# Row counts by Sign steps, mending over 128 partitions, and a new order in stage two of a graph layer

## The chip, the cores and the metric

The kernel runs on 1 core of one Trainium2 chip. The metric is the device time of one execution in microseconds (us); lower is better. Engines are named as in the profile: PE is TensorE (its weight loads are PEld), DVE is VectorE, ACT is ScalarE, POOL is GpSimd, SP is SyncE.

## The reference

Two graph convolutions over 50000 nodes and 50000 edges, and a layer norm of the input plus their result. The edges come sorted by `dst`.

```
def _egnn_conv(x, src, dst, edge_attr, W_msg, W_edge, W_root, b):
    msg = x[src] @ W_msg + edge_attr @ W_edge
    agg = jax.ops.segment_max(msg, dst, num_segments=x.shape[0])
    agg = jnp.where(jnp.isneginf(agg), 0.0, agg)
    return agg + x @ W_root + b

c1 = leaky_relu(_egnn_conv(X, src, dst, edge_attr, W1_msg, W1_edge, W1_root, b1))
c2 = leaky_relu(_egnn_conv(c1, src, dst, edge_attr, W2_msg, W2_edge, W2_root, b2))
out = _layernorm(x + c2)
```

`x` is 50000 x 96, `edge_attr` 50000 x 32, all float32.

## The kernel before

Edges, and later nodes, are worked on in 98 groups of 512 (`GROUPS`, `GROUP`; 128 partitions of `U` = 4), the last one of 336. There are three stages, each a block in which every engine runs its own program: `each_group(body)` writes out `body(g)` for g = 0 to 97 on each engine, and semaphores tie the engines together. The order on an engine is thus the order in which its `body` is written, and an instruction that waits holds all that stand behind it on its engine. `g.back(n)` is the group n before g, `g.on(n)` the one n after.

Stage one (first block) computes the messages of the first convolution per edge. POOL gathers the rows `x[src]` with four indirect transfers a group into one of 8 buffers (`SLOTS`); PE transposes them (`arrive`), ACT copies them out (`features`), PE multiplies (`products`), and DVE takes a running maximum forward and backward along the sorted edges (`running_maximum`, `running_maximum_back`), so that every edge holds the maximum of its node. The result goes to DRAM (`near`), and the transposed features too (`src_side`). Beside this, groups 6 to 60 count how many edges each node has. `BATCH_AT` says in which groups a batch of 8 columns is counted: DVE makes one-hot rows (`rows_hot`, one comparison of 125 x 1024) and one-hot columns (`cols_hot`, eight comparisons of 125 x 392), and PE adds their outer products up in `hist`. After group 61 (`COUNTED` = 62) `finish_counts` turns the counts into positions by a prefix sum. From then on every group also does a lookup (`LOOKUP_A`, later `LOOKUP_B` in stage two): for the sources of 512 edges, the position of the last edge of that node, by products with one-hot tables (`hot_rows` on ACT, `pick_rows` in two halves on PE, `pick_columns` in two halves on DVE). These positions are the indices of stage two's gathers.

Stage two (second block) computes the messages of the second convolution. ACT writes a group's indices (`take_index`, three groups ahead), POOL gathers four times from `near`. PE's `arrive` adds the root product of the stored features and the transposes of the gathered rows in `pre`; ACT scales that (`scale_down`), DVE takes the larger of both (the leaky ReLU) into `feat`; PE's `products` waits for `feat` and makes the messages; DVE scans them forward and backward; PE's `go_back` transposes the result, ACT puts it beside the first convolution's (`put_rows`) and stores both (`both`). Ahead of group 62 DVE searches once where a group boundary cuts a node's run of edges (`find_cuts`).

Between the stages POOL mends these cuts: it gathers up to 97 rows of `both` (`patch_from`, `patch`) and scatters them to their places (`patch_to`), one after the other.

Stage three (third block) gathers both convolutions' maxima per node, in two indirect transfers a group. ACT clears nodes without edges (`clear_empty`), PE adds the root products (`layer1`, `layer2`, with `x_columns` for x transposed `AHEAD` groups early), ACT and DVE do the leaky ReLUs (`bias`, `leak1`, `scale`, `lower`) and the layer norm. SP loads x into `XS` buffers and stores the result.

PE's `body` of stage two begins so:

```
def body(g):
    arrive(g)
    if g.back(1):
        products(g.back(1))
    ...
```

## Time and profile before

| | |
|---|---|
| median of 3 runs | 1418.21 us (1416.85 to 1418.58) |
| the profiled execution | 1418.56 us, of which the span from first to last instruction is 1416.4 |
| mean granted clock of TensorE | 0.939 of full speed |
| PE busy | 1115.0 us (79% of the span) |
| DVE busy | 1164.3 us (82%) |
| ACT busy | 744.4 us (53%) |
| POOL busy | 947.0 us (67%) |
| stage one | until about 518 us |
| stage two | from there to about 1024 us |
| mending | 1024.7 to 1045.8 us |
| stage three | from there to the end |

Shares are averages over three stages that work in different ways, so they say little by themselves; a stage has to be read from its own rows. A busy time of POOL counts an indirect transfer's instruction, which writes the transfer's descriptors, not the time until the data have landed.

### The profile page before, as it was taken

The page shows a single profiled execution, that of the slowest core. Times are in us where ns is not written, and L with a number is a line of the kernel's source. Part 1 is how long each engine was busy: PE and PEld are TensorE (multiplying, and loading weights), DVE is VectorE, ACT ScalarE, POOL GpSimd, SP SyncE. Part 2 cuts the span into 40 slices and gives each one's busy share as a digit, 9 for nine tenths or more (in the row PEclk, how much of TensorE's full clock was granted, in tenths as well). Part 3 has the DMA queues.
Part 4 walks back from the last instruction along what each step waited for, and adds up shares of the span by engine and source line. Part 5 has one row for each costly group of instructions (what it writes and reads, how often), then busy time and mean ns, then how long its engine had stood idle before and what let it go on. Part 6 is the DMA issues. An engine that isn't in the chain of part 4 may idle for free.

```text
span 1416.4 us, 22538 instructions
## 1 busy us (share of the span) xinstructions
PE 1115.0 (79%) x6096; PEld 714.9 (50%) x6096; DVE 1164.3 (82%) x3369; ACT 744.4 (53%) x1669; POOL 947.0 (67%) x999
## 2 busy tenths in 40 slices
PE   3777777775877748788778778887669999999986
PEld 1444444443665535455445445554346666666653
DVE  4699899997986847877777878887509999999999
ACT  1222222222655524444444434443259999999986
POOL 7777777777777757777777777777447555555540
PEclk9799999998999979999999989999779999999998
DMA  7556566564776657777787778777568877777541
GB/s 160 160 152 166 154 160 163 163 175 109 231 212 188 184 143 206 237 223 236 219 237 232 224 203 245 227 231 215 165 199 234 241 221 220 220 218 217 178 146 65
DMA packets 228096, 275.49 MB, mean 194 GB/s; under 512 B 95551, under 2 KB 168519, under 8 KB 227972
## 3 DMA queue, kind: packets, MB, share of 16 engines
q1 hardware_dynamic: 146602, 113.44, 27.2%
q0 software_dynamic: 38176, 77.02, 24.8%
q10 hardware_dynamic: 43194, 83.59, 15.8%
q8 instruction: 51, 0.84, 0.2%
q14 instruction: 73, 0.60, 0.1%
HBM read 171.09 MB, written 102.82 MB: 193 GB/s over the span
## 4 chain that ended last, share of the span: by engine, by line
DVE 24%; POOL 13%; DMA 9%; issue 8%; PE 7%; ACT 1%; ACTq 0%; SPq 0%; POOLq 0%; DVEq 0%
POOL item_b L765 13%; DMA item_b<-near,index_b 6%; DVE c L1085 5%; DVE result L1138 4%; DVE stats L1108 4%; DVE y L1102 4%; DVE c L1092 3%; PE messages_b L792 2%; DVE mean_var L1116 2%; PE picked L207 2%; PE pre_b L782 2%; PE pre_b L778 1%; PE rows_tb L800 1%; DMA patch<-both,patch_from 1%; DMA feat_b<-src_side 1%
## 5 line engine op out<-in xcount | busy, mean ns | idle before, releaser
L398 POOL DMA_INDIRECT item<-in_x,src_all x392 | 382.1, 975 | 121.8 <-issue 118.5
L765 POOL DMA_INDIRECT item_b<-near,index_b x392 | 370.6, 945 | 131.1 <-issue 108.5
L1006 POOL DMA_INDIRECT item_n<-both,pair_first x196 | 186.8, 953 | 148.3 <-ACT item_n L1180 101.3
L226 DVE TENSOR_TENSOR_SCAN messages_b<-bars,messages_b 96x512 f32<-96x512 bf16 x98 | 125.8, 1284 | 97.6 <-PE messages_b L792 96.2
L226 DVE TENSOR_TENSOR_SCAN messages<-bars,messages 96x512 f32<-96x512 bf16 x98 | 125.9, 1285 | 72.9 <-issue 47.4
L207 PE MATMUL picked<-high,src_hot 128*128 128x196 bf16 x784 | 165.7, 262 | 12.8 <-DVE unused L215 12.7
L207 PE MATMUL picked<-low,src_hot 128*128 128x196 bf16 x784 | 164.2, 261 | 0.0
L913 ACT ACTIVATE lower_b<-pre_b,bias_low 96x512 f32<-96x512 f32 x98 | 66.9, 682 | 179.2 <-PE pre_b L782 177.7
L455 PE MATMUL hist<-cols_hot,rows_hot 125*128 125x392 bf16 x400 | 106.7, 396 | 58.3 <-DVE cols_hot L545 58.3
L1180 ACT ACTIVATE item_n<-item_n,filled 128x192 f32<-128x192 f32 x392 | 144.7, 440 | 10.7 <-DMA item_n<-both,pair_first 10.7
L215 DVE SCALAR_TENSOR_TENSOR unused<-iota,src_col,picked 128x196 bf16<-128x196 int16 x392 | 143.4, 401 | 0.0
L195 ACT ACTIVATE src_hot<-src_row,row_of 128x512 bf16<-128x512 bf16 x196 | 130.1, 711 | 16.9 <-ACT feat L643 12.8
L650 ACT ACTIVATE rows_both<-rows_t 128x384 f32<-128x384 f32 x98 | 48.0, 489 | 170.1 <-PE rows_t L447 169.8
L1060 PEld LDWEIGHTS pre<-root,c 97*128 97x128 f32 (+1 forms) x784 | 94.7, 190 | 78.6 <-DVE c L1085 78.4
L782 PE MATMUL pre_b<-ident,item_b 128*96 128x128 f32 x392 | 66.0, 294 | 85.8 <-DMA item_b<-near,index_b 85.4
L1060 PE MATMUL pre<-root,c 97*128 97x96 f32 (+1 forms) x784 | 110.5, 284 | 19.0 <-DVE c L1085 17.5
L782 PEld LDWEIGHTS pre_b<-ident,item_b 128*96 128x96 f32 x392 | 43.7, 132 | 160.0 <-DMA item_b<-near,index_b 142.1
L438 PE MATMUL messages<-feat,w 128*96 128x512 f32 x196 | 111.4, 652 | 11.1 <-ACT feat L643 11.1
L231 DVE TENSOR_TENSOR_SCAN back<-bars,messages 96x512 f32<-96x512 bf16 x98 | 118.1, 1205 | 1.9 <-DVE messages L226 0.5
L231 DVE TENSOR_TENSOR_SCAN back_b<-bars,messages_b 96x512 f32<-96x512 bf16 x98 | 118.0, 1204 | 0.1
L778 PE MATMUL pre_b<-feat_b,root 96*96 96x512 f32 x196 | 101.9, 601 | 18.1 <-DMA feat_b<-src_side 18.1
L792 PE MATMUL messages_b<-feat_b,w 128*96 128x512 f32 x196 | 112.4, 658 | 4.5 <-DVE feat_b L833 4.0
(141 smaller groups left out, 2229.5 us busy)
## 6 DMA issues: line engine op xcount, KB each, us to landing
both<-rows_both ACTq DMA_DIRECT2D x97, 384.0 KB
src_side<-feat ACTq DMA_DIRECT2D x97, 256.0 KB, 2.6
feat_b<-src_side SPq DMA_DIRECT2D x97, 256.0 KB, 4.5
near<-rows_both ACTq DMA_DIRECT2D x97, 192.0 KB
rows_both<-near SPq DMA_DIRECT2D x97, 192.0 KB, 3.7
xs<-in_x SPq DMA_DIRECT2D x97, 192.0 KB, 3.6
out<-result SPq DMA_DIRECT2D x97, 192.0 KB, 3.4
src_row<-src_rows SPq DMA_DIRECT2D x98, 128.0 KB
```

The costliest lines, as they stand in the source:

```text
L195: last = nc.scalar.activation(src_hot[m.pair][:, k, :], src_row[m.quad][:, :], ACT.Sign, bias=row_of[:, k:k + 1])
L207: last = nc.tensor.matmul(picked[:, u, 0:COLS2], src_hot[m.pair][:, k, u:GROUP:U], part[:, k:GROUPS:ROWS2, :], start=(k == 0 and part is h ...
L215: last = nc.vector.scalar_tensor_tensor(out=unused[:, u, :], in0=iota[:, 0:COLS2], scalar=src_col[:, bass.ds(m.index * U + u, 1)], in1=pic ...
L226: return nc.vector.tensor_tensor_scan(found, bars[:, bass.ds(g.start, g.width)], found, first, ALU.add, ALU.max)
L231: return nc.vector.tensor_tensor_scan(back[g.pair][:, 0:g.width][:, ::-1], bars[:, bass.ds(g.start + 1, g.width)][:, ::-1], messages[g.pai ...
L398: p.indirect_dma_start(item[g.slot][0:g.parts, u, 0:D], None, x[:, :], bass.IndirectOffsetOnAxis(ap=src_all[0:g.parts, g.index * U + u:g.i ...
L765: nc.gpsimd.indirect_dma_start(item[g.slot][0:g.parts, u, :], None, near[:, :], bass.IndirectOffsetOnAxis(ap=index[g.slot][0:g.parts, u:u ...
L782: last = nc.tensor.matmul(pre[g.pair][:, u:g.width:U], item[g.slot][0:g.parts, u, :], ident[0:g.parts, 0:g.parts], start=False, stop=(u == ...
L792: nc.tensor.matmul(messages[g.pair][:, 0:g.width], w2[:, :], feat[g.slot][:, 0:g.width], start=True, stop=True).then_inc(messages_ready, 1)
L1006: nc.gpsimd.indirect_dma_start(item[g.index % ITEMS][0:g.parts, 2 * h:2 * h + 2, :].rearrange("p u d -> p (u d)"), None, both[:, :], bass. ...
L1060: last = nc.tensor.matmul(to[0:g.parts, u, :], c1[g.pair][:, u, 0:g.parts], root2[:, :], start=False, stop=(u == U - 1))
L1180: last = s.activation(item[g.index % ITEMS][0:g.parts, u, :], item[g.index % ITEMS][0:g.parts, u, :], ACT.Copy, scale=filled[0:g.parts, ba ...
```

## The change

It has four parts, and some numbers that go with them.

- Counting. `rows_hot` on DVE is gone. ACT makes `rows_step` instead: Sign(row + 0.5 - column), +1 up to the row and -1 behind it, eight activations of 125 x 128 a batch (`rows_steps`). The sums in `hist` are then steps too; `finish_counts` takes them apart by a product with the new table `row_after`, a subtraction and a halving. POOL makes `row_after` by two more selects. The eight copies that made `iota_rows` become one.
- Lookups. Stage one does 34 instead of 36 (`LOOKED1`), the last in group 95; stage two 64 instead of 62, in groups 0 to 89.
- Stage two. On PE `arrive(g)` stands at the end of `body`, behind the product of the group before, its lookup and `go_back`. On DVE the features of g stand behind the backward scan of g - 1.
- Mending over 128 partitions instead of 97; the surplus rows are copied from row 0 to padding rows. SP holds back the x loads from the 13th on until the mending has landed (`AHEAD` 12 instead of 18, `XS` 22 instead of 28). On ACT the first three `bias` stand ahead of `clear_empty`.

```diff
 COUNTED = 62
-LOOKED1 = GROUPS - COUNTED
+LOOKED1 = GROUPS - COUNTED - 2
 ROWS2 = 2
...
 ITEMS = 12
-AHEAD = 18
-XS = 28
+AHEAD = 12
+XS = 22
 RING = 6
...
 LOOKUP_A = {COUNTED + m: m for m in range(LOOKED1)}
-LOOKUP_B = {3 * m // 2: LOOKED1 + m for m in range(COUNTED)}
+LOOKUP_B = {91 * m // 64: LOOKED1 + m for m in range(GROUPS - LOOKED1)}
 assert len(BATCH_AT) == BATCHES and max(BATCH_AT) < COUNTED - 1 and max(LOOKUP_B) < GROUPS
...
         rows_both = [sb(f"rows_both{n}", [P, U, 2 * D]) for n in range(4)]
-        patch_from = sb("patch_from", [CUTS, 1], i32)
-        patch_to = sb("patch_to", [CUTS, 1], i32)
-        patch = sb("patch", [CUTS, 2 * D])
+        patch_from = sb("patch_from", [P, 1], i32)
+        patch_to = sb("patch_to", [P, 1], i32)
+        patch = sb("patch", [P, 2 * D])
...
                                 .then_inc(ident_ready, 1)
+                            p.affine_select(out=row_after[:, :], in_=row_after[:, :], compare_op=ALU.not_equal, fill=1.0,
+                                            base=-1, pattern=[[-1, P]], channel_multiplier=1).then_inc(half_made, 1)
+                            pool.wait_ge(half_made, 1)
+                            p.affine_select(out=row_after[:, :], in_=row_after[:, :], compare_op=ALU.not_equal, fill=-1.0,
+                                            base=1 - P, pattern=[[1, P]], channel_multiplier=P).then_inc(ident_ready, 1)
...
+                        pe.wait_ge(rows_step_ready, b.index + 1)
                         for k in range(HSTEPS):
                             pe.wait_ge(hot_ready, b.index * HSTEPS + k + 1)
-                            last = nc.tensor.matmul(hist[:, :], rows_hot[b.pair][:, :, k], cols_hot[b.pair][:, k, :],
+                            last = nc.tensor.matmul(hist[:, :], rows_step[b.pair][:, k, :], cols_hot[b.pair][:, k, :],
                                                     start=(b.index == 0 and k == 0), stop=False, skip_group_check=True)
...
                     def finish_counts():
-                        pe.wait_ge(ident_ready, 5)
+                        pe.wait_ge(ident_ready, 6)
                         pe.wait_ge(made, 2)
+                        pe.wait_ge(copied, 1)
+                        nc.tensor.matmul(hist[:, :], row_after[:, :], counts[:, :, :], start=True, stop=True)\
+                            .then_inc(counts_shifted, 1)
                         pe.wait_ge(row_sums, 1)
...
                     v.tensor_scalar(none1[:, :], none[:, :], 1.0, None, ALU.add)
-                    for k in range(HSTEPS):
-                        v.tensor_copy(iota_rows[:, :, k], iota[0:HP, 0:P])
+                    v.tensor_copy(iota_row[:, :], iota[0:HP, 0:P]).then_inc(codes_ready, 1)
                     v.memset(middle_last[:, :], float(MIDDLE)).then_inc(steps_ready, 1)
...
                         if b.back(2):
                             dve.wait_ge(hot_used, b.index - 1)
-                        codes = row_code[:, bass.ds(b.index * HSTEPS, HSTEPS)]
-                        v.tensor_tensor(rows_hot[b.pair][:, :, :], iota_rows[:, :, :],
-                                        codes.unsqueeze(1).broadcast_to([HP, P, HSTEPS]), ALU.is_equal)
                         for k in range(HSTEPS):
                             v.tensor_scalar(cols_hot[b.pair][:, k, :], iota[0:HP, :],
...
                         dve.wait_ge(hot_used, HT // HSTEPS)
-                        chain(v.tensor_copy(counts[:, :, :], hist[:, :].rearrange("p (g u) -> p g u", u=U)))
+                        v.tensor_copy(counts[:, :, :], hist[:, :].rearrange("p (g u) -> p g u", u=U)).then_inc(copied, 1)
+                        dve.wait_ge(counts_shifted, 1)
+                        flat = counts[:, :, :].rearrange("p g u -> p (g u)")
+                        chain(v.tensor_tensor(flat, flat, hist[:, :], ALU.subtract))
+                        chain(v.tensor_scalar(flat, flat, 0.5, None, ALU.mult))
                         v.tensor_reduce(row_sum[:, :], counts[:, :, :], AX.X, ALU.add).then_inc(row_sums, 1)
...
+                    def rows_steps(b):
+
+                        if b.back(2):
+                            act.wait_ge(hot_used, b.index - 1)
+                        for k in range(HSTEPS):
+                            column = b.index * HSTEPS + k
+                            last = s.activation(rows_step[b.pair][:, k, :], iota_row[:, :], ACT.Sign,
+                                                bias=row_code[:, column:column + 1], scale=-1.0)
+                        last.then_inc(rows_step_ready, 1)
+
                     def body(g):
...
                         store_features(g)
+                        if g.index in BATCH_AT:
+                            rows_steps(Group(BATCH_AT[g.index]))
                         if g.index in LOOKUP_A:
...
                     place_attr(Group(1))
+                    act.wait_ge(codes_ready, 1)
                     def first_hot():
...
                     def body(g):
-                        arrive(g)
                         if g.back(1):
                             products(g.back(1))
...
                         if g.index in LOOKUP_B:
                             pick_rows(pe, Group(LOOKUP_B[g.index]), 1)
+                        arrive(g)
                     def middle():
...
                     def body(g):
                         if g.back(1):
                             scan_forward(g.back(1))
+                        if g.index in LOOKUP_B:
+                            pick_columns(dve, Group(LOOKUP_B[g.index]), 0)
+                        if g.back(1):
+                            scan_backward(g.back(1))
                         dve.wait_ge(lower_ready, g.index + 1)
                         v.scalar_tensor_tensor(out=feat[g.slot][0:D, 0:g.width], in0=pre[g.pair][:, 0:g.width],
                                                scalar=bias1[:, 0:1], in1=lower[g.pair][:, 0:g.width],
                                                op0=ALU.add, op1=ALU.max).then_inc(feat_ready, 1)
-                        if g.index in LOOKUP_B:
-                            pick_columns(dve, Group(LOOKUP_B[g.index]), 0)
-                        if g.back(1):
-                            scan_backward(g.back(1))
                         if g.index in LOOKUP_B:
                             pick_columns(dve, Group(LOOKUP_B[g.index]), 1)
...
                             .then_inc(patch_ready, 1)
+                    v.memset(patch_from[:, :], 0).then_inc(cuts_cleared, 1)
+                    dve.wait_ge(place_ready, 1)
+                    v.tensor_copy(patch_to[:, :], pad_i[:, :]).then_inc(cuts_cleared, 1)
                     v.memset(dst_g[:, :], 0).then_inc(cuts_cleared, 1)
                     v.memset(dst_p[:, :], 0).then_inc(cuts_cleared, 1)
-                    dve.wait_ge(cuts_cleared, 2)
+                    dve.wait_ge(cuts_cleared, 4)
                     v.memset(dst_p[0:1, 0:1], -1).then_inc(cuts_cleared, 1)
...
                 def body(g):
+                    if g.index == AHEAD:
+                        sp.wait_ge(patched, 32)
                     if g.back(SLOTS):
...
                     if g.back(3):
                         root(g.back(3))
+                    if g.index < 3:
+                        bias(g)
                     if g.on(2):
                         clear_empty(g.on(2))
-                    bias(g)
+                    if g.index >= 3:
+                        bias(g)
                     if g.back(4):
                         normalize_right(g.back(4))
```

What stands where now, at three places. First, PE in stage two, around groups 2 and 3, where `pre_b` is made by the root product and the transposes (`arrive`), `messages_b` is the product and `rows_tb` the back transposes. Before:

```order
L778 MATMUL pre_b0<-feat_b2,root1 96x512
L782 MATMUL pre_b0<-ident,item_b2 96x128 x4
L792 MATMUL messages_b1<-feat_b1,w2 96x512
L800 MATMUL rows_tb<-ident,back_b0 128x96 x4
L778 MATMUL pre_b1<-feat_b3,root1 96x512
L782 MATMUL pre_b1<-ident,item_b3 96x128 x4
L792 MATMUL messages_b0<-feat_b2,w2 96x512
```

And after the change:

```order
L818 MATMUL messages_b0<-feat_b2,w2 96x512
L826 MATMUL rows_tb<-ident,back_b1 128x96 x4
L804 MATMUL pre_b1<-feat_b3,root1 96x512
L808 MATMUL pre_b1<-ident,item_b3 96x128 x4
L818 MATMUL messages_b1<-feat_b3,w2 96x512
```

Before, the root product and transposes of group 3 (`pre_b1`) stand ahead of the product of group 2 (`messages_b0`); now they stand behind it and behind the back transposes of group 1, and the product of group 3 (`messages_b1`) is the next row.

DVE in the same stage, around groups 6 and 7 (L226 is the forward scan, L231 the backward scan, L215 half a lookup, `feat_b` the features). Before:

```order
L226 SCALAR_TENSOR_TENSOR messages_b1<-bars,messages_b0,messages_b1 96x512
L833 SCALAR_TENSOR_TENSOR feat_b6<-pre_b0,bias1,lower_b0 96x512
L215 SCALAR_TENSOR_TENSOR unused,src_last<-iota,src_col,picked 128x196 x2
L231 SCALAR_TENSOR_TENSOR back_b1<-bars,messages_b1 96x512
L215 SCALAR_TENSOR_TENSOR unused,src_last<-iota,src_col,picked 128x196 x2
L226 SCALAR_TENSOR_TENSOR messages_b0<-bars,messages_b1,messages_b0 96x512
```

And after:

```order
L226 SCALAR_TENSOR_TENSOR messages_b0<-bars,messages_b1,messages_b0 96x512
L215 SCALAR_TENSOR_TENSOR unused,src_last<-iota,src_col,picked 128x196 x2
L231 SCALAR_TENSOR_TENSOR back_b0<-bars,messages_b0 96x512
L863 SCALAR_TENSOR_TENSOR feat_b7<-pre_b1,bias1,lower_b1 96x512
L215 SCALAR_TENSOR_TENSOR unused,src_last<-iota,src_col,picked 128x196 x2
L226 SCALAR_TENSOR_TENSOR messages_b1<-bars,messages_b0,messages_b1 96x512
```

The features of a group moved from between the scans of the group before to behind both.

Second, DVE in the counting stretch of stage one, two groups. Before:

```order
L226 SCALAR_TENSOR_TENSOR messages1<-bars,messages0,messages1 96x512
L542 TENSOR_TENSOR rows_hot1<-iota_rows,row_code 125x1024
L545 TENSOR_SCALAR cols_hot1<-iota,col_code 125x392 x8
L231 SCALAR_TENSOR_TENSOR back1<-bars,messages1 96x512
L226 SCALAR_TENSOR_TENSOR messages0<-bars,messages1,messages0 96x512
L542 TENSOR_TENSOR rows_hot0<-iota_rows,row_code 125x1024
L545 TENSOR_SCALAR cols_hot0<-iota,col_code 125x392 x8
```

And after:

```order
L226 SCALAR_TENSOR_TENSOR messages1<-bars,messages0,messages1 96x512
L554 TENSOR_SCALAR cols_hot1<-iota,col_code 125x392 x8
L231 SCALAR_TENSOR_TENSOR back1<-bars,messages1 96x512
L226 SCALAR_TENSOR_TENSOR messages0<-bars,messages1,messages0 96x512
L554 TENSOR_SCALAR cols_hot0<-iota,col_code 125x392 x8
L231 SCALAR_TENSOR_TENSOR back0<-bars,messages0 96x512
```

The comparison of 125x1024 is gone from each group; the scans and the column comparisons stand as they did.

Third, ACT at the start of stage three (`item_n` is the clearing, `biased` the bias). Before:

```order
L1180 ACTIVATE item_n1<-item_n1,filled 128x192 x4
L1180 ACTIVATE item_n2<-item_n2,filled 128x192 x4
L1196 ACTIVATE biased0<-pre1_0,bias1_low 96x512
L1189 ACTIVATE x_cols0<-x_t0 96x512
L1180 ACTIVATE item_n3<-item_n3,filled 128x192 x4
L1196 ACTIVATE biased1<-pre1_1,bias1_low 96x512
```

And after:

```order
L1211 ACTIVATE item_n1<-item_n1,filled 128x192 x4
L1227 ACTIVATE biased0<-pre1_0,bias1_low 96x512
L1211 ACTIVATE item_n2<-item_n2,filled 128x192 x4
L1220 ACTIVATE x_cols0<-x_t0 96x512
L1227 ACTIVATE biased1<-pre1_1,bias1_low 96x512
L1211 ACTIVATE item_n3<-item_n3,filled 128x192 x4
```

The bias of group 0 moved ahead of the clearing of group 2, and that of group 1 ahead of the clearing of group 3.

## Rows read from the trace of the kernel before

**Rows 1.** Busy time by stretch: start:end, length, engine busy (instructions), clock, DMA share, GB/s.

```profile
core 0: us, PE busy (x) PEld busy (x) DVE busy (x) ACT busy (x) POOL busy (x), PEclk, DMA share, GB/s
62.00:335.00 273.00, 204.62 (x917) 119.43 (x916) 252.71 (x540) 75.44 (x162) 208.52 (x212) 0.99 0.60 161
519.00:1024.00 505.00, 390.12 (x2170) 243.71 (x2170) 386.13 (x812) 218.06 (x415) 370.58 (x392) 0.92 0.76 220
1070.00:1380.00 310.00, 297.32 (x1677) 195.35 (x1676) 306.87 (x1377) 293.08 (x765) 168.16 (x177) 1.00 0.71 212
```

**Rows 2.** POOL gathers by line; then single ones: start us, us, engine, line.

```profile
L398 POOL DMA_INDIRECT item<-in_x,src_all x392 | 382.1, 975 | 121.8 <-issue 118.5 <-DMA src_all<-in_src 2.8 <-PE item_t L429 0.6
...
L765 POOL DMA_INDIRECT item_b<-near,index_b x392 | 370.6, 945 | 131.1 <-issue 108.5 <-ACT index_b L905 18.9 <-PE pre_b L782 3.7
...
506.27 0.95 POOL L398 DMA_INDIRECT item<-in_x,src_all  x1 [0.30 <-issue]
...
519.78 0.97 POOL L765 DMA_INDIRECT item_b<-near,index_b  x1 [11.88 <-ACT index_b L905]
...
1008.60 0.95 POOL L765 DMA_INDIRECT item_b<-near,index_b  x1 [0.30 <-issue]
```

**Rows 3.** Timeline of POOL and VectorE (DVE) at the start and in the counting stretch.

```profile
13.02 3.01 POOL L398 DMA_INDIRECT item<-in_x,src_all  x1 [0.30 <-issue]
...
62.18 1.21 POOL L398 DMA_INDIRECT item<-in_x,src_all  x1 [0.30 <-issue]
...
63.04 0.67 DVE L542 TENSOR_TENSOR rows_hot<-iota_rows,row_code 125x1024 bf16<-125x1024 bf16 x1
...
324.62 1.20 POOL L398 DMA_INDIRECT item<-in_x,src_all  x1 [0.30 <-issue]
...
326.08 2.06 DVE L545 TENSOR_SCALAR cols_hot<-iota,col_code 125x392 bf16<-125x392 int16 x8
...
326.13 0.94 POOL L398 DMA_INDIRECT item<-in_x,src_all  x1 [0.31 <-issue]
```

**Rows 4.** Timeline of stage two: VectorE, PE and ScalarE (ACT) around two groups.

```profile
546.11 0.72 DVE L833 SCALAR_TENSOR_TENSOR feat_b<-pre_b,bias,lower_b 96x512 f32<-96x512 f32 x1
...
546.88 1.10 PE L792 MATMUL messages_b<-feat_b,w 128*96 128x512 f32 x2 [0.48 <-DVE feat_b L833]
...
549.73 1.02 PE L778 MATMUL pre_b<-feat_b,root 96*96 96x512 f32 x2
...
550.59 0.60 PE L782 MATMUL pre_b<-ident,item_b 128*96 128x128 f32 x4
...
551.23 0.69 ACT L913 ACTIVATE lower_b<-pre_b,bias_low 96x512 f32<-96x512 f32 x1 [0.83 <-PE pre_b L782]
...
568.28 1.02 PE L792 MATMUL messages_b<-feat_b,w 128*96 128x512 f32 x2
...
569.61 1.02 PE L778 MATMUL pre_b<-feat_b,root 96*96 96x512 f32 x2
```

**Rows 5.** Timeline of VectorE: first and last instruction of the search for cuts.

```profile
838.26 0.68 DVE L867 TENSOR_TENSOR first<-dst_g,dst_p 98x512 f32<-98x512 int32 x1
...
843.48 0.15 DVE L886 TENSOR_SCALAR patch_from<-next_first 97x1 int32<-97x1 f32 x1
```

**Rows 6.** Timeline of stage two: first features, last product.

```profile
537.46 0.75 DVE L833 SCALAR_TENSOR_TENSOR feat_b<-pre_b,bias,lower_b 96x512 f32<-96x512 f32 x1 [17.50 <-ACT lower_b L913]
...
1016.39 1.43 PE L792 MATMUL messages_b<-feat_b,w 128*96 128x336 f32 x2 [1.19 <-DVE feat_b L833]
```

**Rows 7.** Timeline of POOL in the mending, and the first clearing after it.

```profile
1024.70 2.14 POOL L1016 DMA_INDIRECT patch<-both,patch_from  x1 [15.16 <-DMA both<-rows_both]
...
1045.81 0.97 POOL L1006 DMA_INDIRECT item_n<-both,pair_first  x1 [7.78 <-DMA both<-patch,patch_to]
...
1050.16 1.49 ACT L1180 ACTIVATE item_n<-item_n,filled 128x192 f32<-128x192 f32 x4 [7.99 <-DMA item_n<-both,pair_first]
```

**Rows 8.** Timeline of ScalarE at the start of stage three.

```profile
1052.62 1.49 ACT L1180 ACTIVATE item_n<-item_n,filled 128x192 f32<-128x192 f32 x4 [0.97 <-DMA item_n<-both,pair_first]
...
1056.60 0.67 ACT L1196 ACTIVATE biased<-pre,bias_low 96x512 f32<-96x512 f32 x1
```

24 lines of the change are left out of this document (14 added, 10 removed).

## Prediction

> **What bounds the kernel now.** I read the busy times of each stage first. Stage two (519 to 1024 us) shows no engine near its limit: 390 us of PE, 386 of VectorE, 371 of POOL in 505. Stage three (from 1070) shows VectorE busy 307 of 310 us [rows 1]. A stage whose engines are all at three quarters is bound by a chain, so I looked for an engine that never waits for data. That is POOL. In stage two its first gather starts at 519.78 and its last, the 392nd, at 1008.60: 488.82 / 391 = 1.25 us each, of which 0.945 is the instruction and the rest a fixed gap, and four make one group of 5.0 us [rows 2]. Stage one has the same 392 gathers, but their mean is 975 ns against 945, which is 0.030 x 392 = 11.8 us that POOL lost there [rows 2]. So stages one and two are paced by POOL, the mending by two transfers in sequence, and stage three by VectorE.
>
> Where did POOL lose 11.8 us? One gather at 13.02 took 3.01 instead of 0.94. In the counting stretch 30 gathers, from 62.18 to 324.62, took 1.20 or 1.21, and each of those has VectorE's 125x1024 comparison starting 0.86 us into it (63.04 against 62.18) [rows 3]. A gather beside the eight column comparisons alone stays at 0.94 (326.13, while they run from 326.08 to 328.14) [rows 3]. 30 x 0.26 = 7.8 us, 2.07 from the gather at 13.02, and some 2 us in smaller pieces: that is the 11.8.
>
> **The change part by part.** The sum is made against the profiled execution, 1418.56 us (span 1416.4), which lies 0.35 above the median of 1418.21.
>
> Counting. The 50 row comparisons leave VectorE, and so do the eight strided copies at the start. If the comparison is what stretches POOL's gathers, stage one's last gather (506.27 [rows 2]) comes 2.0 + 7.6 us earlier. POOL itself gets two more selects ahead of its ninth gather; no row prices them here, between nothing and one gather's slot of 1.25; I take 0.6, nearer the middle. Together **-9.0** (bounds -3, if the column comparisons take over the collisions, and -11). The work reappears on ScalarE as eight Sign steps a group. The nearest row is a clear of 128x192, four in 1.49 us, so 0.37 each and at most 3.0 for eight [rows 8]; ScalarE was busy 75 of 273 us in that stretch, 1.4 a group [rows 1]. 4.4 a group lies under the 5.0 of the gathers, which hide it. If that cover were gone, each tenth of a microsecond above 5.0 would cost 50 x 0.1 = 5 us. The closing arithmetic on the counts gains a matrix product and two passes on VectorE, some 3 us, but the gathers run up to eight slots ahead (40 us), so POOL does not see it.
>
> A rule of the Trainium skill ("SBUF — State Buffer", section "Who interferes with whom") speaks against this: a two-input VectorE operation has no mode that takes both ports and is inferred not to keep POOL from writing descriptors, while a one-input comparison can. By that rule the column comparisons, which stay, would be to blame and 7.6 of the 9.0 would not come; by the 30 rows the row comparisons are, and I take the rows.
>
> Two lookups move from stage one's last two groups into stage two. PE's lookup work of a group is 2.85 - 1.33 = 1.52 us [rows 4]; in the last groups part of it stands ahead of the last product: between 0 and -1.5, taken as **-0.5**, because PE falls idle there anyway until the last gather lands.
>
> Stage two. Today PE issues the transposes of group g ahead of the product of group g-1. Two groups are in flight, and PE can fill the time in which ScalarE and VectorE finish the features of g. After the change the order is product of g-1, lookups, back transposes, and only then root product and transposes of g; the product of g stands next, and it waits for its features, which need those transposes, then ScalarE, then VectorE. This is a closed chain, one group after another. Its length for a group with a lookup, from one stretch in which PE never waits for a gather [rows 4]: product, two half lookups and back transposes 546.88 to 549.73, 2.85; root product to first transpose 0.86; transposes 0.60; hand-over 0.04; ScalarE 0.69; hand-over to VectorE, taken as 0.04 too; VectorE 0.72; hand-over 0.05 (546.11 + 0.72 = 546.83, product at 546.88). Sum **5.85**. Without a lookup the first piece is 568.28 to 569.61, 1.33, and the sum **4.33**. VectorE's scans and lookup passes of g-1 lie beside PE's part and end before the features are due; if they did not, they would lengthen the loop. POOL's 5.0 is thus shorter than a loop with a lookup and longer than one without. Of the 97 loops from the first product to the last, 63 hold a lookup: 63 x 5.85 + 34 x 4.33 = 515.8 us, 5.32 on average. The gathers cannot hold it back, since PE already starts late: the first features are finished at 537.46 + 0.75 = 538.21 [rows 6], 18.4 after the first gather, and the product follows at 538.3, 18.5 after it. The search for the cuts, 838.26 to 843.63 on VectorE [rows 5], is hidden today because two groups are in flight. In the chain it stands between two features: between 0 and 5.4, taken as 4.0, near the upper end, since only PE's product and the wait behind it overlap it. So first gather to last product is 18.5 + 515.8 + 4.0 = 538.3, against 1016.39 - 519.78 = 496.6 now [rows 2, 6]: **+41.7** (bounds +36 and +50).
>
> Mending. Gather and scatter of 97 rows take 11.1 and 10.0 us from start to start, 1024.70 to 1045.81 [rows 7]. The nearest 128-row gathers are those of group 0 of stage three: the first starts at 1045.81, the second one slot of 1.25 later, and both have landed when the clearing starts at 1050.16, so 3.1 to 4.35 [rows 7]. With the twelve x loads still beside the gather I take 5.5, and 4.9 for the scatter with its hand-over: 10.4 for 21.1, **-10.7** (bounds -4, if the loads were the cause, and -14). The x loads held back for it start together with stage three's first gathers. What that costs those gathers lies between 0 and 3; I take **+1.5**.
>
> First biases. ScalarE is free at 1052.62 + 1.49 = 1054.11, but the first bias starts at 1056.60, behind the clearing of group 2 [rows 8]. Ahead of it the first bias can come 2.5 earlier, and VectorE, which bounds the stage, starts by so much sooner: **-2.2** (bounds 0 and -2.5), since the next biases wait for products as well.
>
> Sum: -9.0 - 0.5 + 41.7 - 10.7 + 1.5 - 2.2 = +20.8. 1418.56 + 20.8 = **1439**, 1.5% slower.
>
> **The rivals.**
> The other side: stage two stays paced by POOL. Lookup-free loops of 4.33 lie under 5.0 and eight buffers could even out the rest; against it, 63 loops of 5.85 pile up 0.85 each. Then the 41.7 falls away: 1439 - 42 = 1397. It decides where the mean loop reaches (515.8 - 20.8) / 97 = 5.10 instead of 5.32; below that the change is faster. Chance 10%.
> The column comparisons, not the row comparisons, stretch POOL's gathers, or take over once the row comparisons are gone: the 7.6 do not come, 1439 + 7.6 = 1447. For it: they run 2.06 us of each 5, so a gather's end falls among them in every group. Against it: the short gather at 326.13, and the 30 long ones that line up with the row comparison [rows 3]. Chance 10%. The rule of the Trainium skill above ("SBUF — State Buffer") would have it so.
> The 97 rows are not what makes the mending slow, but the loads beside it: 1439 + 6.7 = 1446. The first twelve loads still run. Chance 7%.
> TensorE's clock falls more often, as PE now waits about 1.5 us in every group. PE's part of a loop, 2.85 + 0.86 + 0.60 = 4.3 us, doubles at the lower level; a mean of 5% of the groups there adds 97 x 0.05 x 4.3 = 21: 1460. Against it: in the counting stretch PE was busy 205 of 273 us at a granted clock of 0.99 [rows 1]. Chance 6%.
>
> **How the numbers follow.** The forecast has 67%; its own range is 1430 to 1449. To leave out no more than two in ten I take 1425 to 1453, which holds it and the rivals at 1446 and 1447, and leaves out 1397 and 1460. A change under 0.2%, 2.8 us, is about what a measurement of this kernel cannot tell from none. Faster by more comes from the first rival alone: 10%. Within 0.2% needs most bounds to go one way: 4%. Slower: 86%.
>
> **What would show it.** Stage one's gathers at a mean near 950 ns and a last one near 497. In stage two POOL waiting between groups, for the indices that ScalarE writes; products 5.8 apart with a lookup, 4.3 without; PE's wait before the product put down to VectorE's features. Patch gather and scatter of some 5 us each. If POOL's gathers in stage two still run 1.25 apart to the end, the forecast is wrong in its largest term.

## The result, and the profile after

The changed kernel takes 1461.41 us, the median of four runs (1451.60, 1456.49, 1466.34 and 1468.22), against 1417.53 before (1415.67 to 1418.58): a ratio of 1.0306, interval 1.0262 to 1.0349. The forecast was 1439 with a range of 1425 to 1453; the direction holds, the size does not. The profiled execution is the shortest, 1451.60 us (span 1449.6), 33.2 us of span above before, where +20.8 was forecast. I compare traces with this one and come to the longer runs further down.

Stage by stage, first the busy times in the same three stretches as [rows 1]: stretch, length, then busy time (and instructions) of PE, its weight loads, VectorE, ScalarE and POOL, the granted clock, the DMA share and GB/s.

```profile
62.00:335.00 273.00, 210.73 (x917) 109.80 (x916) 229.05 (x500) 182.51 (x538) 207.47 (x216) 0.93 0.57 164
513.00:1068.00 555.00, 380.84 (x2196) 238.49 (x2194) 400.21 (x826) 208.56 (x416) 370.10 (x393) 0.97 0.67 201
1090.00:1400.00 310.00, 301.15 (x1716) 200.25 (x1715) 303.20 (x1350) 296.73 (x769) 171.82 (x181) 1.00 0.72 217
```

ScalarE has taken over work in the counting, 183 us busy, and still has room. Stage two now lasts 555 us with two more lookups in it, and every engine idles more. GpSimd's groups by line, as in [rows 2], say where its idle time comes from (line, shapes, count, busy time, mean ns, idle time before and what ended it):

```profile
L402 POOL DMA_INDIRECT item<-in_x,src_all x392 | 375.3, 957 | 122.5 <-issue 119.0 <-DMA src_all<-in_src 3.1 <-PE item_t L438 0.3
L791 POOL DMA_INDIRECT item_b<-near,index_b x392 | 370.2, 944 | 178.2 <-issue 112.9 <-ACT index_b L934 65.3
```

Stage one's gathers have a mean of 957 ns instead of 975, not the 944 of stage two, so 392 x 0.013 = 5.1 us are still lost there. In stage two POOL waits 65.3 us for the indices that ScalarE writes: it is no longer what paces the stage. What does is seen in the timeline of a loop without a lookup, from one product to the next (start, duration, engine, line):

```profile
1037.98 1.10 PE L818 MATMUL messages_b<-feat_b,w 128*96 128x512 f32 x2 [1.60 <-DVE feat_b L863]
1038.92 0.61 PE L826 MATMUL rows_tb<-ident,back_b 96*128 96x96 f32 x4
1039.37 1.02 PE L804 MATMUL pre_b<-feat_b,root 96*96 96x512 f32 x2
1040.23 0.60 PE L808 MATMUL pre_b<-ident,item_b 128*96 128x128 f32 x4
1040.87 0.68 ACT L942 ACTIVATE lower_b<-pre_b,bias_low 96x512 f32<-96x512 f32 x1 [2.63 <-PE pre_b L808]
1041.65 0.72 DVE L863 SCALAR_TENSOR_TENSOR feat_b<-pre_b,bias,lower_b 96x512 f32<-96x512 f32 x1
1042.43 1.10 PE L818 MATMUL messages_b<-feat_b,w 128*96 128x512 f32 x2 [1.60 <-DVE feat_b L863]
```

Each row starts about where the one before it ends, and the last is the first again: 4.45 us. Only the features start 0.10 us behind ScalarE's copy, which ends at 1041.55. They follow VectorE's own backward scan there, which lies in the same loop behind the forward scan:

```profile
1039.12 1.29 DVE L226 TENSOR_TENSOR_SCAN messages_b<-bars,messages_b 96x512 f32<-96x512 bf16 x1 [1.19 <-PE messages_b L818]
1040.51 1.22 DVE L231 TENSOR_TENSOR_SCAN back_b<-bars,messages_b 96x512 f32<-96x512 bf16 x1
```

So a loop without a lookup has two paths of nearly the same length, one through PE and ScalarE and one through VectorE's scans. VectorE has no idle time ahead of the features in any of these 34 groups; in the 64 groups with a lookup it waits there for ScalarE's copy. With a lookup the loop is 707.66 - 701.78 = 5.88:

```profile
701.78 1.10 PE L818 MATMUL messages_b<-feat_b,w 128*96 128x512 f32 x2 [1.55 <-DVE feat_b L863]
707.66 1.10 PE L818 MATMUL messages_b<-feat_b,w 128*96 128x512 f32 x2 [1.56 <-DVE feat_b L863]
712.11 1.10 PE L818 MATMUL messages_b<-feat_b,w 128*96 128x512 f32 x2 [1.56 <-DVE feat_b L863]
```

In both, PE stands still for 1.55 us or a little more for VectorE's features, 151.8 us over the 97 loops. The search for cuts [rows 5] now lies in the chain; its first instruction, the product it holds up, and the product ahead of it:

```profile
860.77 1.10 PE L818 MATMUL messages_b<-feat_b,w 128*96 128x512 f32 x2 [1.55 <-DVE feat_b L863]
...
867.19 0.68 DVE L893 TENSOR_TENSOR first<-dst_g,dst_p 98x512 f32<-98x512 int32 x1
...
870.12 1.92 PE L818 MATMUL messages_b<-feat_b,w 128*96 128x512 f32 x2
```

From product to product that is 9.35 us instead of 5.88. Last the mending and the start of stage three, to be held against [rows 7, 8]:

```profile
1067.92 0.96 POOL L1047 DMA_INDIRECT patch<-both,patch_from  x1 [17.09 <-DMA both<-rows_both]
...
1072.84 1.02 POOL L1051 DMA_INDIRECT both<-patch,patch_to  x1 [3.96 <-DMA patch<-both,patch_from]
...
1076.42 0.98 POOL L1037 DMA_INDIRECT item_n<-both,pair_first  x1 [2.56 <-DMA both<-patch,patch_to]
...
1083.63 1.49 ACT L1211 ACTIVATE item_n<-item_n,filled 128x192 f32<-128x192 f32 x4 [4.65 <-DMA item_n<-both,pair_first]
...
1088.75 0.75 DVE L1116 SCALAR_TENSOR_TENSOR c<-pre,bias,biased 96x512 f32<-96x512 f32 x1 [21.99 <-ACT biased L1227]
```

The mending is down from 21.1 to 8.5 us. But the first clearing starts 7.2 us after the first gather (4.35 in [rows 7]) and VectorE's first leak 12.33 after it.

The 33.2 us by stretches of the two traces, with what the prediction had for the same stretch:

| stretch | before | after | change | forecast |
|---|---|---|---|---|
| start to first gather of stage two | 519.78 | 512.78 | -7.0 | -9.5 |
| first gather of stage two to patch gather | 504.9 | 555.1 | +50.2 | +41.7 |
| mending | 21.1 | 8.5 | -12.6 | -10.7 |
| first gather of stage three to the end | 370.6 | 373.2 | +2.6 | -0.7 |

### The profile page after: what moved, and what is told of

It reads as the page before. It is cut to its first block, busy times and chain, and to the rows that moved or that the text cites. A ratio compares the mean times of both kernels' runs of the same rounds, so it can differ in the third digit from the quotient of the medians.

```text
span 1449.6 us, 22958 instructions
## 1 busy us (share of the span) xinstructions
PE 1109.6 (77%) x6098; PEld 698.2 (48%) x6098; DVE 1148.7 (79%) x3317; ACT 845.6 (58%) x2069; POOL 937.2 (65%) x1001
## 4 chain that ended last, share of the span: by engine, by line
DVE 33%; PE 22%; ACT 4%; issue 3%; DMA 2%; SPq 0%; DVEq 0%; ACTq 0%; POOL 0%; POOLq 0%
PE messages_b L818 7%; PE picked L207 6%; DVE feat_b L863 5%; DVE c L1116 4%; DVE result L1169 4%; DVE stats L1139 4%; PE pre_b L804 4%; DVE y L1133 4%; DVE c L1123 3%; ACT lower_b L942 3%; DVE messages_b L226 3%; DVE back_b L231 3%; PE rows_tb L826 2%; PE pre_b L808 2%; DVE mean_var L1147 2%
## 5 line engine op out<-in xcount | busy, mean ns | idle before, releaser
L791 POOL DMA_INDIRECT item_b<-near,index_b x392 | 370.2, 944 | 178.2 <-issue 112.9
L402 POOL DMA_INDIRECT item<-in_x,src_all x392 | 375.3, 957 | 122.5 <-issue 119.0
L818 PE MATMUL messages_b<-feat_b,w 128*96 128x512 f32 x196 | 110.3, 645 | 151.8 <-DVE feat_b L863 151.8
L226 DVE TENSOR_TENSOR_SCAN messages<-bars,messages 96x512 f32<-96x512 bf16 x98 | 126.0, 1285 | 94.3 <-issue 61.7
L226 DVE TENSOR_TENSOR_SCAN messages_b<-bars,messages_b 96x512 f32<-96x512 bf16 x98 | 126.0, 1286 | 75.1 <-PE messages_b L818 75.1
L207 PE MATMUL picked<-high,src_hot 128*128 128x196 bf16 x784 | 160.1, 257 | 15.7 <-DVE unused L215 12.4
L207 PE MATMUL picked<-low,src_hot 128*128 128x196 bf16 x784 | 159.1, 256 | 0.0
L215 DVE SCALAR_TENSOR_TENSOR unused<-iota,src_col,picked 128x196 bf16<-128x196 int16 x392 | 143.9, 402 | 0.4 <-PE picked L207 0.3
L195 ACT ACTIVATE src_hot<-src_row,row_of 128x512 bf16<-128x512 bf16 x196 | 129.9, 711 | 16.3 <-ACT feat L656 12.1
L682 ACT ACTIVATE rows_step<-iota_row,row_code 125x128 bf16<-125x128 bf16 x400 | 122.3, 388 | 20.4 <-ACT feat L656 20.4
L438 PE MATMUL item_t<-ident,item 128*128 128x128 f32 x392 | 68.6, 302 | 81.6 <-DMA item<-in_x,src_all 62.3
L863 DVE SCALAR_TENSOR_TENSOR feat_b<-pre_b,bias,lower_b 96x512 f32<-96x512 f32 x98 | 72.4, 739 | 71.2 <-ACT lower_b L942 71.2
L656 ACT ACTIVATE feat<-item_t 128x512 f32<-128x512 f32 x98 | 58.4, 596 | 120.4 <-PE item_t L438 110.6
L447 PE MATMUL messages<-feat,w 128*96 128x512 f32 x196 | 116.5, 679 | 10.3 <-ACT feat L656 10.3
L231 DVE TENSOR_TENSOR_SCAN back_b<-bars,messages_b 96x512 f32<-96x512 bf16 x98 | 118.5, 1209 | 3.9 <-DVE messages_b L226 0.5
L231 DVE TENSOR_TENSOR_SCAN back<-bars,messages 96x512 f32<-96x512 bf16 x98 | 118.0, 1205 | 1.8
L465 PE MATMUL hist<-cols_hot,rows_step 125*128 125x392 bf16 x400 | 102.1, 366 | 15.6 <-DVE cols_hot L554 14.9
```

Source lines behind the costliest of these rows:

```text
L195: last = nc.scalar.activation(src_hot[m.pair][:, k, :], src_row[m.quad][:, :], ACT.Sign, bias=row_of[:, k:k + 1])
L207: last = nc.tensor.matmul(picked[:, u, 0:COLS2], src_hot[m.pair][:, k, u:GROUP:U], part[:, k:GROUPS:ROWS2, :], start=(k == 0 and part is h ...
L215: last = nc.vector.scalar_tensor_tensor(out=unused[:, u, :], in0=iota[:, 0:COLS2], scalar=src_col[:, bass.ds(m.index * U + u, 1)], in1=pic ...
L226: return nc.vector.tensor_tensor_scan(found, bars[:, bass.ds(g.start, g.width)], found, first, ALU.add, ALU.max)
L231: return nc.vector.tensor_tensor_scan(back[g.pair][:, 0:g.width][:, ::-1], bars[:, bass.ds(g.start + 1, g.width)][:, ::-1], messages[g.pai ...
L402: p.indirect_dma_start(item[g.slot][0:g.parts, u, 0:D], None, x[:, :], bass.IndirectOffsetOnAxis(ap=src_all[0:g.parts, g.index * U + u:g.i ...
```

## The experiments

The theory was that stage two's new order closes a chain from product through root product, transposes, ScalarE and VectorE to the next product, and that this alone makes the kernel slower, while the other parts gain. Rivals: the order matters little and something else costs; VectorE's order, not PE's, closes the chain; TensorE's clock is what lengthens it.

**The order put back, and the order alone.** One kernel has the whole change with stage two's order of PE and VectorE as before; the other is the kernel before with only this order changed.

```diff
 def body(g):                      # PE; on VectorE the features ahead of the lookup again
+    arrive(g)
     if g.back(1):
         products(g.back(1))
...
-    arrive(g)
```

> The changed kernel with stage two's order on PE and VectorE as it was before; everything else as changed. Theory A, the closed chain on PE: the 50 us that stage two gained between its first gather and the patch fall away, so 1418 - 5.5 (stage one's gathers) - 1.5 (its end) - 12.6 (mending) + 2.6 (stage three) = 1401, POOL's gathers in stage two again 1.25 us apart to the end, and the times of the runs as close together as those of the kernel before, within 3 us. Rival B, that the loss sits in the other parts (two more lookups in stage two, cuts, held-back x loads): above 1430.

> The kernel before with only stage two's new order on PE and VectorE. It has 62 lookups there, so 61 loops of 5.87 and 36 of 4.45 from first to last product. Theory A: 518 us plus 5 for the cuts and 1 to 2 for cold spots, against 478 from the first features to the last product before, so +45: 1463, more in runs with a lower mean clock, and runs that differ by 10 us or more. Rival B: within 10 us of 1418.

Measured beside 1416.39 before: 1399.56 with the order put back (ratio 0.9879, 0.9863 to 0.9896) and 1465.39 with the order alone (1.0346, 1.0329 to 1.0363). The order costs 49 us by itself and the other parts gain 17; both expectations hold to 2.5 us. Together they make +32, where the shortest run of the changed kernel lies 34 above the kernel before. With the order alone products stood 5.86 apart with a lookup and 4.46 without, as in the changed kernel, and stage two, from its first gather to the patch gather, took 556.3 us for 555.1. What did not hold is the spread expected of the second kernel: its runs lay 3 us apart.

**Only VectorE's order put back.** PE keeps its new order; on VectorE the features of g stand ahead of the lookup and the backward scan of g-1 again.

```diff
+    dve.wait_ge(lower_ready, g.index + 1)
+    v.scalar_tensor_tensor(out=feat[g.slot]...).then_inc(feat_ready, 1)
     if g.index in LOOKUP_B:
         pick_columns(dve, Group(LOOKUP_B[g.index]), 0)
     if g.back(1):
         scan_backward(g.back(1))
-    dve.wait_ge(lower_ready, g.index + 1)
-    v.scalar_tensor_tensor(out=feat[g.slot]...).then_inc(feat_ready, 1)
```

> The changed kernel with only VectorE's order in stage two put back (features ahead of the lookup pass and the backward scan), PE's order as changed. Theory A: VectorE's order lies beside PE's part of the chain, so the same as the changed kernel within 5 us, 1450 to 1470. Rival C, that it is VectorE's order which stretches the loop, since the features stand behind the backward scan: 1400 to 1410.

Measured: 1513.25 (1.0706, 1.0673 to 1.0739). Both theories were wrong: it is some 50 us slower than the changed kernel. The timeline shows a longer loop (VectorE's line 859 makes the features, 231 is the backward scan):

```profile
701.15 1.10 PE L818 MATMUL messages_b<-feat_b,w 128*96 128x512 f32 x2 [1.56 <-DVE feat_b L859]
...
701.69 1.21 DVE L231 TENSOR_TENSOR_SCAN back_b<-bars,messages_b 96x512 f32<-96x512 bf16 x1
...
702.96 0.72 PE L826 MATMUL rows_tb<-ident,back_b 96*128 96x96 f32 x4
...
704.36 1.02 PE L804 MATMUL pre_b<-feat_b,root 96*96 96x512 f32 x2
...
707.37 1.10 PE L818 MATMUL messages_b<-feat_b,w 128*96 128x512 f32 x2 [1.56 <-DVE feat_b L859]
```

This loop is 6.22, and those without a lookup are mostly 5.39 instead of 4.45. PE's back transposes at 702.96 wait for a scan that VectorE can begin only behind the features and half a lookup, so the scan has entered the chain with a lookup too. VectorE's new order is therefore not what costs the 49 us; given PE's new order it is needed.

**The wait filled.** PE issues the product of g-1, then at once root product and transposes of g, then lookup and back transposes, so that it has these to do while the features of g are made; VectorE's order is as before.

```diff
 def body(g):
     if g.back(1):
         products(g.back(1))
+    arrive(g)
     if g.index in LOOKUP_B:
         pick_rows(pe, Group(LOOKUP_B[g.index]), 0)
     ...
-    arrive(g)
```

> The changed kernel with PE's order product of g-1, root product and transposes of g, then lookup and back transposes, and VectorE's order as before. The product still stands ahead of the transposes, but the lookup now fills the wait for ScalarE and VectorE. Theory A, which blames the empty wait and not the product's place: PE's loop is 0.93 + 1.46 + the larger of 1.5 and 1.9, so 4.3, VectorE's about 4.6, both under the gathers' 5.0; stage two is paced by POOL again, its tail shorter by some 3 us: 1398, runs within 3 us. Rival D, that any order with the product first is slow: above 1430.

Measured: 1395.35 (1391.66 to 1396.03; ratio 0.9848, 0.983 to 0.9866). It beats both kernels, and the product still stands ahead of the transposes: not that step, but what is left for PE to do behind the transposes, decides. PE's wait for the features falls from 151.8 us to 41.1, and POOL's idle time ahead of its gathers from 178.2 to 129.9, as in the kernel before (131.1).

**ScalarE's step made twice.** If the copy that ScalarE scales is on the chain, a second one must show in full; with the wait filled it must not.

```diff
+s.activation(lower[g.pair]..., pre[g.pair]..., ACT.Identity, ...).then_inc(lower_half, 1)
+act.wait_ge(lower_half, g.index + 1)
 s.activation(lower[g.pair]..., pre[g.pair]..., ACT.Identity, ...).then_inc(lower_ready, 1)
```

> The changed kernel (1461 us) with ScalarE's scaled copy of the root product made twice in stage two, the second behind the first, to show whether it lies on the path that sets the end. Theory A: it does in all 98 groups, since TensorE waits for the features that VectorE makes from it: 98 times 0.68 us and a semaphore's way, 65 to 80 us more, 1525 to 1540 us. Rival B: GpSimd's gathers or VectorE's work still set stage two's length and the copy is hidden: below 1475 us.

> The kernel with the wait filled (product of the group before, then root product and transposes, then lookup; 1395.35 us) with ScalarE's scaled copy made twice in stage two, the second behind the first. Theory A: there TensorE has other work while the features are made, so most of the 98 times 0.72 us stays hidden behind GpSimd's gathers: 1395 to 1420 us. Rival B: the same chain bounds this order too, and it takes as much longer as the changed kernel did at full clock: 1465 us or more.

Measured: in the changed kernel 1591.58 (two runs; ratio 1.1243, 1.1221 to 1.1266), in the one with the wait filled 1414.35 (ratio 0.9987, 0.9971 to 1.0003). In the second the copy costs 19 us, most of the 98 x 0.72 = 70.6 being hidden, as expected: POOL's last gather starts at 1003.16 instead of 999.79, and the rest comes behind it, where no gather hides anything. In the first it was in the chain in all groups, but cost 130, not 65 to 80. PE's wait, summed in the view of waits (line, waited for, us, times, longest), grew by 219.8 - 151.8 = 68.0, which is the copy:

```profile
PE messages_b L819 <- DVE feat_b L864: 219.8, 97, 2.3
```

The rest shows in stage two's clock. First the changed kernel with the copy made twice, then the changed kernel itself:

```profile
550.00:1150.00 600.00, 401.70 (x2017) 248.76 (x2015) 363.85 (x763) 248.79 (x464) 325.90 (x347) 0.87 0.56 165
```

```profile
550.00:1050.00 500.00, 354.57 (x2078) 223.45 (x2076) 375.45 (x779) 196.68 (x393) 343.88 (x365) 0.99 0.69 207
```

With a wait of 2.27 us in each loop the granted clock was 0.87 of full speed, that is, part of the time at the lower of its two levels (1.2 of 2.4 GHz); with 1.55 us it was 0.99. PE's work in the loop then takes longer, and PE's work is on the chain.

**PE kept busy while it waits.** Ahead of the wait for the features PE multiplies a constant into the place of the coming product, four times 128 columns; the product overwrites it. Once in the kernel with the copy made twice, once in the changed kernel.

```diff
+for n in range(4):
+    nc.tensor.matmul(messages[g.pair][:, n * P:(n + 1) * P], w2[:, :], ident[:, :], start=True, stop=True)
 pe.wait_ge(feat_ready, g.index + 1)
```

> The kernel with the scaled copy made twice (1591.6 us), with four matmuls of a constant (the identity, 128 columns each) into the place of the coming product ahead of TensorE's wait for the features, to keep it busy for about 1.1 of the 2.3 us; they add nothing to the result. Theory A: of the 130 us that the second copy cost, some 60 are the clock that fell to 0.86 in stage two; with less idling it stays nearer to 1.0 and most of the 60 come back: 1520 to 1545 us. Rival B: the clock is not what made it long, and the extra matmuls only add work: 1585 us or more.

> The changed kernel with the same four matmuls of a constant ahead of TensorE's wait for the features in stage two (1.1 of its 1.55 us). Theory A: the clock then no longer falls there, and every run is as long as the shortest of the changed kernel: 1450 to 1456 us, with a spread of 5 us or less. Rival B: the runs stay spread over 10 us or more, or the matmuls delay the product: 1462 us or more.

Measured: 1521.25 (1.0736, 1.0719 to 1.0753) and 1450.21 (1445.66 to 1450.79; 1.0229, 1.021 to 1.0249). In the first, stage two has its clock back, and 70 of the 130 us come back with it:

```profile
550.00:1100.00 550.00, 422.18 (x2740) 299.41 (x2741) 367.56 (x769) 253.63 (x475) 333.08 (x354) 0.99 0.61 184
```

What is left, 1521 - 1450 = 71, is 98 times 0.72. In the second every run is below the shortest of the changed kernel, with 5 us between them.

**The changed kernel once more.**

> The changed kernel once more, for pairs of time and mean granted clock: its four runs went from 1451.6 us at a mean clock of 0.954 to 1468.2 at 0.934. Theory A: the runs differ by how often TensorE's clock falls while it waits for the features, so that time and mean clock go against each other again (the runs at 0.93 to 0.94 take 1465 to 1470 us, those at 0.95 and above 1450 to 1458), and in a profile of a long run the falls of clock in stage two make up its extra length. Rival B: the runs differ in something else, such as the DMA transfers, and time and clock don't go together.

Measured: 1468.79, 1453.58, 1454.23, 1454.40, 1456.30 and 1455.43 us, with mean clocks of 0.932, 0.944, 0.939, 0.949, 0.950 and 0.940 (ratio 1.0269, 1.0255 to 1.0283). Theory A holds in part: time and mean clock do not go together among the shorter runs (1454.23 at 0.939, 1456.30 at 0.950), but the one long run does have the lowest clock. It is the profiled one, so its end can be held against the other trace. Products of the last groups, which hold no lookup, first in the long run:

```profile
1033.42 1.10 PE L818 MATMUL messages_b<-feat_b,w 128*96 128x512 f32 x2 [1.60 <-DVE feat_b L863]
1038.22 1.10 PE L818 MATMUL messages_b<-feat_b,w 128*96 128x512 f32 x2 [1.95 <-DVE feat_b L863]
1043.95 2.02 PE L818 MATMUL messages_b<-feat_b,w 128*96 128x512 f32 x2 [1.55 <-DVE feat_b L863]
1050.72 2.02 PE L818 MATMUL messages_b<-feat_b,w 128*96 128x512 f32 x2 [1.56 <-DVE feat_b L863]
```

and PE's busy time and granted clock in four stretches of 10 us there, beginning with the one in which it falls:

```profile
1030.00:1040.00 10.00, 6.45 (x30) 0.98 0.63 182
1040.00:1050.00 10.00, 7.61 (x18) 0.50 0.66 188
1050.00:1060.00 10.00, 7.72 (x19) 0.50 0.39 122
1060.00:1070.00 10.00, 7.94 (x19) 0.50 0.23 72
```

In the short run the corresponding groups kept a clock of 1.00:

```profile
1030.00:1040.00 10.00, 6.45 (x29) 1.00 0.74 239
1040.00:1050.00 10.00, 6.51 (x29) 1.00 0.58 172
```

With the same 6.45 us of work in the ten, one run keeps the clock and the other loses it at 1039 and does not get it back before the end of the stage: 6.77 us a loop instead of 4.45. From 1038.22 the last six loops take 38.4 us, against 26.5 from 1033.54 in the short run: 11.9 of the 17.1 us between the two spans. Another 3.9 come in three loops earlier in the stage, each of which begins with a product of 1.9 us or more: 8.01 for 6.88, 8.32 for 6.99, and one more of 7.34 where 5.87 is usual. Three of the ten runs of this kernel were long (1466 to 1469), seven short (1451.6 to 1456.5); the two long ones without a trace have the next lowest mean clocks, 0.934 and 0.936. Why the clock falls in one run and not in another stays open.

**Counting by VectorE again,** on the kernel with the order put back (1399.56), in which POOL's gathers pace both stages, so that a gain in stage one is not lost in stage two. The eight strided copies at the start are back too.

```diff
+v.tensor_tensor(rows_hot[b.pair]..., iota_rows..., codes..., ALU.is_equal)     # VectorE
...
-last = s.activation(rows_step[b.pair][:, k, :], iota_row[:, :], ACT.Sign, ...)  # ScalarE
```

> The kernel with stage two's order put back (1399.56 us) and the counting's rows compared by VectorE again, as in the kernel before; the rest of the change stays. Theory A: the Sign steps give stage one what its trace shows, 5.5 to 7 us at the first gather of stage two, and nothing elsewhere: 1405 us (1403 to 1408), with the third gather's collision of 3 us and the thirty of 1.2 us back. Rival B: the column comparisons would have stretched as many gathers anyway, and the Sign steps are worth nothing in the end: 1400 us (1398 to 1402).

Measured: 1405.66 (0.9926, 0.9909 to 0.9942), 6.1 more, as theory A had it. The kernel before took 1415.07 beside these runs and those of the next experiment, and 1416.39 beside the kernel with the order put back, so such a difference is uncertain by some 1.3 us. The mean gather of stage one is back at 978 ns:

```profile
L398 POOL DMA_INDIRECT item<-in_x,src_all x392 | 383.2, 978 | 121.9 <-issue 118.7 <-DMA src_all<-in_src 2.9 <-PE item_t L429 0.3
```

**97 rows again, with the loads still held; and 128 rows with the loads free,** both on the kernel with the order put back.

The first kernel (`patch_to` and `patch` likewise):

```diff
-patch_from = sb("patch_from", [P, 1], i32)
+patch_from = sb("patch_from", [CUTS, 1], i32)
```

The second:

```diff
-AHEAD = 12
-XS = 22
+AHEAD = 18
+XS = 28
...
-if g.index == AHEAD:
-    sp.wait_ge(patched, 32)
```

> The kernel with stage two's order put back (1399.56 us), the mending over 97 partitions again, with the x loads still held back until it is over. Theory A: the 97 rows alone made the mending long, its instructions 2.1 us instead of 1.0 and its gather 11 us instead of 4.9, so the 12.6 us come back: 1411 us (1408 to 1414). Rival B: the x loads beside it made it long, and without them 97 rows take little more than 128: 1401 us (1399 to 1404).

> The kernel with stage two's order put back (1399.56 us), the mending over 128 partitions, but the x loads not held back and as many ahead as in the kernel before (28 and 18). Theory A: the mending stays near 8.5 us (up to 10), and the 2.9 us by which the released loads delay stage three's first clearing are gone: 1398 us (1396 to 1400). Rival B: the loads beside it stretch the mending to 13 us or more: 1404 us (1402 to 1410).

Measured: 1409.11 with 97 rows (0.9955, 0.9941 to 0.9969) and 1399.89 with the loads free (0.9887, 0.987 to 0.9903). POOL's mending in the first:

```profile
1021.13 2.14 POOL L1044 DMA_INDIRECT patch<-both,patch_from  x1 [13.49 <-DMA both<-rows_both]
1031.67 2.19 POOL L1048 DMA_INDIRECT both<-patch,patch_to  x1 [8.40 <-DMA patch<-both,patch_from]
1040.05 0.98 POOL L1034 DMA_INDIRECT item_n<-both,pair_first  x1 [6.19 <-DMA both<-patch,patch_to]
```

and in the second:

```profile
1019.02 0.96 POOL L1045 DMA_INDIRECT patch<-both,patch_from  x1 [14.26 <-DMA both<-rows_both]
1024.52 1.02 POOL L1049 DMA_INDIRECT both<-patch,patch_to  x1 [4.55 <-DMA patch<-both,patch_from]
1030.33 0.98 POOL L1035 DMA_INDIRECT item_n<-both,pair_first  x1 [4.79 <-DMA both<-patch,patch_to]
```

18.9 us and 11.3, against 9.6 in the kernel that both are made from. So the rows are worth 9.3, and they come out of the total (9.5). Holding the loads back is worth 1.7 in the mending and nothing in the total (0.3 us, within the spread): the first leak of stage three comes 9.5 us after its first gather with the loads free and 11.8 with them held. The total lies in theory A's range, but not for its reason, since the mending took 11.3 and not up to 10; rival B's 13 us and more did not come either.

## Why the prediction was wrong

The mechanism of its largest term was right: stage two's chain, with POOL no longer pacing, shown by the order alone (+49.0), by the order put back (-16.8), and by ScalarE's second copy. The sizes were not. The median lies 22 us above the forecast. Of these, 12.4 are in the shortest run, which by itself lies inside the range: chain +8.5, stage three +3.3, start to stage two +2.5, mending -1.9. The rest is what the median lies above the shortest run, 9.8.

**The chain, "+41.7 (bounds +36 and +50)".** This is the step that failed: +50.2 in the shortest run. The loop with a lookup was right (5.87 for 5.85, 63 times, +1.3). The loop without one came out at 4.45 for 4.33: 34 x 0.12 = +4.1. The prediction let VectorE's scans "end before the features are due" and gave them nothing. Without a lookup they do not end before: product to forward scan 1.14, to backward scan 1.39, to features 1.14, to the next product 0.78 make 4.45 by themselves, so the loop could not have been 4.33. PE's path is as long only because its step from product to root product takes up to 1.44 instead of the 1.33 of [rows 4]; in the last loops it takes 1.38, and the loop is 4.45 all the same. The cuts cost 4.6 over two loops instead of 4.0. The first loop, at a low clock, took 6.88 and one further loop at a low clock 7.35, together +2.5. These make the 8.5. What is missing in one loop of a closed chain counts as often as the loop runs, here 34 times.

**The clock, a rival at 6%.** "The clock falls more often, as PE now waits about 1.5 us in every group": in the profiled short run it hardly did (0.99). In the one long run with a trace it did, above all at the end of the stage, and the other two long ones have the next lowest mean clocks. Two of these three were among the four that make the median of 1461.41; over all ten it is 1455.9, still outside the range, as are six of the seven short runs. The chance was too small, and its working ("a mean of 5% of the groups") had no row behind it. Against the rival the prediction held the 0.99 of the counting stretch and passed over the row of stage two itself, which had 0.92 [rows 1].

**Stage one, "-9.0 (bounds -3, if the column comparisons take over the collisions)".** Stage one's last gather comes 5.5 earlier, the first gather of stage two 7.0, so that the two lookups moved out of stage one were worth 1.5 and not the 0.5 taken. The row comparisons were the cause of the 30 long gathers [rows 3]: these are gone in the changed kernel, they come back with the comparisons, and putting those back, with the copies at the start, costs 6.1 us. But 17 gathers of 1.0 to 1.67 us now lie in the counting stretch, each beside column comparisons, such as

```profile
277.44 1.92 DVE L554 TENSOR_SCALAR cols_hot<-iota,col_code 125x392 bf16<-125x392 int16 x8
277.82 1.67 POOL L402 DMA_INDIRECT item<-in_x,src_all  x1 [0.30 <-issue]
```

So the rival on the column comparisons, 10%, was half true: about 3.5 us are missing from the 9.0, and these 17 lose 4.2 against 0.944. The prediction had read from the short gather at 326.13 [rows 3] that the column comparisons alone cost nothing, but six gathers beside them took 1.04 to 1.22 in the same trace. Most gathers beside them stay below 1.0, over 90 in either trace; what singles out the others stays open. The 5.5 is one trace's figure too: in the eleven traces with the Sign steps the last gather starts between 499.3 and 504.3, in the three without them between 506.3 and 507.5. The Trainium skill ("SBUF — State Buffer", section "Who interferes with whom") lets one-input comparisons of VectorE contend with POOL, and this trace agrees, 1.67 us for 0.94. It has two-input ones contend with POOL's reads of SBUF and infers that they keep out of descriptor writing. Here a gather's instruction is stretched by them all the same, 1.20 or 1.21 us in 30 cases [rows 3]; whether in its reads or in its descriptors no run tells.

**Mending, "-10.7".** -12.6, inside its bounds, and the rows are the cause (9.3), not the loads (1.7): that rival fell. The Trainium skill ("DMA: Bandwidth & Descriptors", section "Why a DMA increments its semaphore by 16 and not by 1") has a transfer spread over the largest number of engines, up to 16, that divides its partitions: all 16 for 128, one for 97. The traces agree: from the gather's start to the scatter's it takes 10.5 us for 97 rows and 5.5 for 128, in the two fences above, and while the 97 rows are scattered (1033 to 1040 us) the mean busy share of the 16 DMA engines is 0.07, about one of 16.

**Loads released "+1.5" and first biases "-2.2", together -0.7.** Measured +2.6 for the whole of stage three. The first clearing starts 2.9 later behind the first gather than before, which is the bound of 3 and not the 1.5; with the loads free it is still 6.0 behind it, 1.7 later than before, and no run tells whether the loads or the shorter mending do that. The biases' step holds where the loads are free: from clearing to first leak 3.5 us instead of 7.14, and the first leak 9.5 after the first gather instead of 11.49, -2.0. It was not tried by itself. With the loads held the first leak comes 0.8 later than before (12.33 for 11.49); where the rest of the 2.6 arises is not shown, and the eleven traces with the loads held have 371.1 to 373.4 us for the stage, against 370.6 before.

**The other side** (POOL still pacing) is excluded by POOL's 65.3 us of waiting.

## What to carry to other kernels

When an order makes one engine wait for what it has just set off, count the closed loop hand-over by hand-over, and a second time through every engine that has work of its own between two steps (here VectorE's scans). Add every one-off job of these engines, and compare the mean loop with the pace of the engine that bounds now. Then look for work of another group that the waiting engine could do meanwhile: the product ahead of the transposes costs 49 us where PE has nothing behind them, and gains 4 (1395.35 for 1399.56) where the lookup and the back transposes follow. A wait on TensorE in such a loop also puts the clock at risk, and its price is on the chain.

## What was not expected of the hardware

The clock can be lost in one run and kept in the next with the same rows: at 6.45 us of work in ten, one trace stays at 1.00 and the other goes to 0.50 and remains there to the last product, 37 us later. Added idling of 0.72 us a loop took the mean of a whole stage from 0.99 to 0.87, and four matmuls of a constant brought it back to 0.99.

A gather's instruction on POOL takes 2.14 us for 97 rows and 0.96 for 128, and the transfer behind it takes longer too, so padding a transfer with rows that nobody needs made it faster.
